# Delta-rule chunks: unrolled, with the state recursion in parts between the next pair's work

### What does this kernel compute?

```python
def step(S, inp):
    qt, kt, vt, gt, bt = inp
    S = S * jnp.exp(gt)[..., None, None]
    v_new = vt - jnp.einsum('bhk,bhkv->bhv', kt, S)
    S = S + bt[..., None, None] * (kt[..., :, None] * v_new[..., None, :])
    o = jnp.einsum('bhk,bhkv->bhv', qt, S)
    return (S, o)
S0 = jnp.zeros((B, H, DK, DV), x.dtype)
_, o = jax.lax.scan(step, S0, (tm(q), tm(k), tm(v), tm(g), tm(beta)))
```

### What does the change do?

The hardware loop becomes straight code for four pairs. The recursion of pair i - 1 is cut into six parts (`from_state`, `solve`, `outputs_and_state`, for each of its two chunks), which stand between the parts of pair i in the program of TensorE, and likewise on ScalarE and VectorE. In `outputs_and_state` the six 32-row products with S come first and the six 128-row products with U after them, in one accumulation per bank. Outputs and `p1` share PSUM bank 6, U and the state update bank 7, so that the levels have banks 0 to 5 to themselves. The transposes rotate over three pairs of banks and are copied by two copies per head (scaled and raw) in place of one. The scaled transposes, `k_to_end`, `AT` and `Y` have two buffers; `em` and `t0` are gone (done in place, or in `bs`). Staging of pair i + 1 stands after level 3 of pair i, that of the first pair ahead of the wait for the masks.

```diff
 def l2_delta_chunks(core, d):
-    kd = s.sb("k_to_end", [P, 2, HK])
-    st = s.sb("staged_T", [DK, H, 8, P])
+    kd = s.sb("k_to_end", [P, 2, 2, HK])
+    sT = s.sb("scaled_T", [DK, 2, H, 4, P])
+    rT = s.sb("raw_T", [DK, H, 4, P])
-    em = s.sb("decays_masked", [P, B, 2, HALF])
-    AT = s.sb("AT", [P, B, 4, P])
-    t0 = s.sb("joined0", [P, B, 4, P])
-    Y = s.sb("Y", [P, B, 4, P])
+    AT = s.sb("AT", [P, 2, B, 4, P])
+    Y = s.sb("Y", [P, 2, B, 4, P])
...
+    def level(i, k, b):
+        return B * LEVELS * i + B * k + b + 1
...
         @block.gpsimd
+            stage(0)
             pool.wait_ge(masks_loaded, 16)
-            with pool.Fori(0, NT // 2) as i:
+            for i in range(PAIRS):
...
+                    if k == 3 and i + 1 < PAIRS:
+                        stage(i + 1)
 
         @block.tensor
         def _(pe):
-            with pe.Fori(0, NT // 2) as i:
+            def from_state(n):
+                i, e = n // 2, n % 2
+                pe.wait_ge(s_done, n + 1)
+                if n:
+                    pe.wait_ge(o_sb, n)
+                for h in range(H):
+                    last = nc.tensor.matmul(ps[:, 6, h * DV:(h + 1) * DV], sT[:, i % 2, h, 2 * e + 1, :],
+                                            S[:, h, :], start=True, stop=True)
+                last.then_inc(p1_ps, 1)
+
+            def solve(n):
+                i, e = n // 2, n % 2
+                if e == 0:
+                    pe.wait_ge(yx_done, level(i, LEVELS - 1, B - 1))
+                pe.wait_ge(r_done, n + 1)
+                for h in range(H):
+                    b, j = place(e, h)
+                    last = nc.tensor.matmul(ps[:, 7, h * DV:(h + 1) * DV], Y[:, i % 2, b, j, :], R[:, h, :],
+                                            start=True, stop=True)
+                last.then_inc(u_ps, 1)
+
+            def outputs_and_state(n):
+                i, e = n // 2, n % 2
+                for h in range(H):
+                    nc.tensor.matmul(ps[:, 6, h * DV:(h + 1) * DV], sT[:, i % 2, h, 2 * e, :], S[:, h, :],
+                                     start=h == 0, stop=False)
+                pe.wait_ge(u_sb, n + 1)
+                for h in range(H):
+                    b, j = place(e, h)
+                    last = nc.tensor.matmul(ps[:, 6, h * DV:(h + 1) * DV], AT[:, i % 2, b, j, :], U[:, h, :],
+                                            start=False, stop=h == H - 1)
+                last.then_inc(o_ps, 1)
+                for h in range(H):
+                    last = nc.tensor.matmul(ps[0:DK, 7, h * DV:(h + 1) * DV],
+                                            kd[:, i % 2, e, h * DK:(h + 1) * DK], U[:, h, :], start=True, stop=True)
+                last.then_inc(sd_ps, 1)
...
-                for e in range(2):
-                    pe.wait_ge(s_done, 2 * i + e + 1)
-                    for h in range(H):
-                        last = nc.tensor.matmul(ps[:, 6, h * DV:(h + 1) * DV], kqT(e, 1, h),
-                                                S[:, h, :], start=True, stop=True)
-                    last.then_inc(p1_ps, 1)
...
-                    for h in range(H):
-                        b, j = place(e, h)
-                        to = slice(h * DV, (h + 1) * DV)
-                        nc.tensor.matmul(ps[:, 4, to], kqT(e, 0, h), S[:, h, :],
-                                         start=True, stop=False)
-                        last = nc.tensor.matmul(ps[:, 4, to], AT[:, b, j, :], U[:, h, :], start=False, stop=True)
-                    last.then_inc(o_ps, 1)
...
+            for i in range(PAIRS):
+                if i:
+                    from_state(2 * i - 2)
+                turn(i)
+                decay_logs(i)
+                if i:
+                    solve(2 * i - 2)
+                products(i)
+                if i:
+                    outputs_and_state(2 * i - 2)
+                turn_first(i)
+                if i:
+                    from_state(2 * i - 1)
+                join(i, 0)
+                if i:
+                    solve(2 * i - 1)
+                join(i, 1)
+                if i:
+                    outputs_and_state(2 * i - 1)
+                for k in range(2, LEVELS):
+                    join(i, k)
+            for n in (NT - 2, NT - 1):
+                from_state(n)
+                solve(n)
+                outputs_and_state(n)
 
         @block.scalar
...
-                    nc.scalar.activation(st[:, h, :, :].rearrange("p a n -> p (a n)"),
-                                         ps[0:DK, 2 * (h % 2):2 * (h % 2) + 2, :].rearrange("p b n -> p (b n)"),
+                    nc.scalar.activation(flat(sT[:, i % 2, h, :, :]), ps[0:DK, 2 * (h % 3), :],
+                                         ACT.Copy).then_inc(st_done, 1)
+                    nc.scalar.activation(flat(rT[:, h, :, :]), ps[0:DK, 2 * (h % 3) + 1, :],
                                          ACT.Copy).then_inc(st_done, 1)
...
         @block.vector
...
+            nc.vector.memset(S[:], 0.0).then_inc(s_done, 1)
+            stage(0)
+            dve.wait_ge(masks_loaded, 16)
+            for i in range(PAIRS):
+                if i:
+                    right_side(2 * i - 2)
+                first(i, 0)
+                first(i, 1)
+                if i:
+                    next_state(2 * i - 2)
+                first(i, 2)
+                if i:
+                    right_side(2 * i - 1)
+                join(i, 0)
+                join(i, 1)
+                if i:
+                    next_state(2 * i - 1)
+                for k in range(2, LEVELS):
+                    join(i, k)
+                    if k == 3 and i + 1 < PAIRS:
+                        stage(i + 1)
+            for n in (NT - 2, NT - 1):
+                right_side(n)
+                next_state(n)
```

More of the change, by code:

```diff
@@ L2231, in l2_delta_chunks @@
     HK = H * DK
+    PAIRS = NT // 2
     LEVELS = 6
@@ L2282, in _, with stage @@
         def _(pool):
-            pool.wait_ge(masks_loaded, 16)
-            with pool.Fori(0, NT // 2) as i:
[L2285 to L2293, removed]
-                        for e in range(2):
[L2295 to L2298, removed]
+            def stage(i):
+                nc.gpsimd.tensor_copy(sg[:, :, 2:4, :].rearrange("p e a n -> p e (a n)"),
+                                      d.nat[:, 2 * i:2 * i + 2, 0:QK]).then_inc(copied, 1)
+                for b in range(2):
+                    nc.gpsimd.tensor_tensor(bm[:, b, :, :], four(d.tri[:, 2, :]),
+                                            d.beta[:, 2 * i + b, 0:4].unsqueeze(2).to_broadcast([P, 4, P]),
+                                            ALU.mult).then_inc(bmask, 1)
+                for e in range(2):
+                    nc.gpsimd.tensor_tensor(bm[:, 2, 2 * e:2 * e + 2, :],
+                                            d.tri[:, 2, :].unsqueeze(1).to_broadcast([P, 2, P]),
+                                            d.beta[:, 2 * i + e, 4:6].unsqueeze(2).to_broadcast([P, 2, P]),
+                                            ALU.mult).then_inc(bmask, 1)
+            stage(0)
+            pool.wait_ge(masks_loaded, 16)
+            for i in range(PAIRS):
                 pool.wait_ge(bmask, 4 * i + 4)
@@ L2318, in _, with turn @@
+            def turn(i):
                 pe.wait_ge(staged, i + 1)
@@ L2320, in _, with decay_logs @@
                 for h in range(H):
[L2321 to L2325, removed]
+                    if h >= 3:
+                        pe.wait_ge(st_done, 2 * (H * i + h - 2))
+                    elif i:
+                        pe.wait_ge(yx_done, level(i - 1, LEVELS - 1, h))
+                    for a in range(4):
+                        for e in range(2):
+                            to = 2 * (h % 3) + a // 2
+                            last = nc.tensor.transpose(ps[0:DK, to, (2 * e + a % 2) * P:(2 * e + a % 2 + 1) * P],
                                                        sg[:, e, a, h * DK:(h + 1) * DK], ident[:])
                     last.then_inc(turned, 1)
+            def decay_logs(i):
                 pe.wait_ge(summed, i + 1)
                 for b in range(B):
[L2330 to L2333, removed]
+                    pe.wait_ge(st_done, 2 * (H * i + b + 4))
                     for j in range(4):
@@ L2338, in _, with products @@
                                      stop=True).then_inc(d_ps, 1)
-                pe.wait_ge(st_done, H * i + H)
+            def products(i):
                 for b in range(B):
@@ L2343, in _, with turn_first @@
                         to = slice(j * P, (j + 1) * P)
-                        nc.tensor.matmul(ps[:, 2 * b, to], kqT(e, 3, h), kqT(e, 3, h), start=True, stop=True)
-                        last = nc.tensor.matmul(ps[:, 2 * b + 1, to], kqT(e, 3, h), kqT(e, 2, h), start=True,
-                                                stop=True)
+                        q, k = rT[:, h, 2 * e, :], rT[:, h, 2 * e + 1, :]
```

(159 more changed lines are left out.)

62 lines of the change are left out of this document (10 added, 52 removed).

### What did one profiled run look like?

The page is one execution under the profiler, slowest core; times in us unless marked ns, Lnnn a source line. Parts: engine busy times, 40 slices in busy tenths (PEclk is TensorE's granted clock), DMA queues, the critical chain, the costliest instruction groups (busy, mean ns, idle before and its releaser), DMA issues. The chain is left out here.

```text
span 4029.8 us, 59505 instructions
## 1 busy us (share of the span) xinstructions
PE 3425.7 (85%) x18336; PEld 2687.8 (67%) x18336; DVE 2462.0 (61%) x4855; ACT 1960.6 (49%) x3926; POOL 1666.5 (41%) x1286
## 2 busy tenths in 40 slices
PE   5788697589888888879986888888888887998979
PEld 4566585268566666658865777756666665887867
DVE  4677554944677777765455333357777776545554
ACT  3777434333566666653333222146666665333333
POOL 1665121922566666632203333156666663221211
PEclk8999898999899999999987777789999999999989
DMA  2000231432111000013310000011100001332222
GB/s 79 18 27 3 83 110 58 141 97 88 54 27 27 22 22 22 21 42 119 109 34 5 0 0 0 10 52 27 28 23 22 22 21 42 119 111 81 88 84 76
DMA packets 81041, 202.86 MB, mean 50 GB/s; under 512 B 16923, under 2 KB 20123, under 8 KB 80662
## 3 DMA queue, kind: packets, MB, share of 16 engines
q1 hardware_dynamic: 80774, 201.26, 16.1%
q10 hardware_dynamic: 144, 0.07, 0.0%
HBM read 171.39 MB, written 4.69 MB: 44 GB/s over the span
## 5 line engine op out<-in xcount | busy, mean ns | idle before, releaser
L1209 POOL TENSOR_TENSOR probs<-probs,row_inverse 128x640 f32<-128x640 f32 (+7 forms) x640 | 733.1, 1147 | 596.4 <-DVE row_inverse L1235 579.0
L548 PE MATMUL psUp<-xnT_part,weights_part 128*128 128x512 f32 x3456 | 839.6, 393 | 3.3 <-POOL weights_part L522 1.3
L548 PEld LDWEIGHTS psUp<-xnT_part,weights_part 128*128 128x128 f32 x3456 | 634.3, 189 | 124.8 <-POOL weights_part L522 3.3
L525 POOL TENSOR_TENSOR weights_part<-weights,weights_part 128x768 fp32r<-128x768 f32 x136 | 250.9, 1848 | 1025.1 <-ACT weights_part L598 1025.1
L1223 DVE TENSOR_REDUCE neg_max<-psS 128x1 f32<-128x640 f32 (+7 forms) x640 | 477.2, 746 | 165.5 <-PE psS L1114 165.0
L1192 ACT ACTIVATE probsT_part<-psT 128x512 fp32r<-128x512 f32 (+1 forms) x960 | 439.9, 489 | 274.0 <-PE psT L1126 272.5
L1250 DVE TENSOR_TENSOR probsT_part<-psT,probsT_part 128x512 fp32r<-128x512 f32 (+1 forms) x960 | 505.2, 551 | 101.5 <-ACT probsT_part L1192 85.1
L1126 PE MATMUL psT<-ident,probs 128*128 128x128 f32 x2880 | 453.0, 280 | 109.1 <-DVE probsT_part L1250 83.7
L1176 ACT ACTIVATE probs<-psS,neg_max 128x640 f32<-128x640 f32 (+7 forms) x640 | 474.2, 741 | 77.1 <-DVE neg_max L1223 72.4
L559 PEld LDWEIGHTS psDown<-weights_part,hidden_part 128*128 128x128 f32 x3456 | 457.9, 195 | 56.3 <-issue 23.3
L559 PE MATMUL psDown<-weights_part,hidden_part 128*128 128x256 f32 x3456 | 468.2, 287 | 31.2 <-DVE hidden_part L709 31.2
(11 more groups left out here) (317 smaller groups left out, 4973.0 us busy)
## 6 DMA issues: line engine op xcount, KB each, us to landing
gates<-gate_rows SPq DMA_DIRECT2D x136, 512.0 KB, 4.0
weights<-in_l_ffn SPq DMA_DIRECT2D x148, 384.0 KB, 4.4
qk_swapped<-qk_raw SPq DMA_DIRECT2D x384, 64.0 KB, 2.0
bc_broadcast<-bc_rows SPq DMA_DIRECT2D x32, 512.0 KB, 4.4
w_group<-in_l_wgroup SPq DMA_DIRECT2D x16, 384.0 KB, 3.2
q_whole<-q_steps SPq DMA_DIRECT2D x32, 128.0 KB
w_o_group<-in_l_wo SPq DMA_DIRECT2D x16, 256.0 KB, 2.7
rope<-in_l_rope SPq DMA_DIRECT2D x2, 1024.0 KB, 5.7
```

What stands on the lines that cost most here:

```text
L525: nc.gpsimd.tensor_tensor(w[1][:, j, :], wt[:, j, :], w[0][:, j, :].bitcast(F32), ALU.subtract).then_inc(w_split, 1)
L548: last = nc.tensor.matmul(psU[:, u % 2, g, :], wp[:, j, g * D + k * P:g * D + (k + 1) * P], xp[:, k, cols(half)], start=n == 0, stop=n == ...
L1209: self.nc.gpsimd.tensor_tensor(self.p[:, n % 4, 0:w], self.p[:, n % 4, 0:w], self.rinv[:, at:at + 1].to_broadcast([P, w]), ALU.mult).then_ ...
```

### What were the times without the change?

| | us |
|---|---|
| median of three runs | 4028.41 (4026.26 to 4034.68) |
| the profiled execution, its time | 4031.66 |
| the profiled execution, its span | 4029.8 |
| the chunk stage in it, from the first to the last instruction on the state | 2149 to 2594 |
| TensorE matmuls busy, whole span | 3425.7 (85%) |
| VectorE busy | 2462.0 (61%) |
| ScalarE busy | 1960.6 (49%) |
| GpSimd busy | 1666.5 (41%) |

### What was predicted before the run?

TensorE was taken to bound the levels, with the recursion a lone chain behind them. Savings of 72 us (weaving), 8 (last recursion) and 3 (start) made 83 off 4028 us; predicted 3944 us, between 3924 and 3966.

### Did it help?

Run time went down by 1.5%.

| | before | changed |
|---|---|---|
| median | 4027.34 us (4 runs, 4019.94 to 4034.68) | 3968.02 us (4 runs, 3956.5 to 3974.33) |
| ratio | | 0.9854, 95% interval 0.9831 to 0.9877 |
| span of the profiled execution | 4029.8 us | 3964.2 us |
| chunk stage in it, clearing of the state to its last update | 444.4 us | 379.7 us |

The kernel is 59 us faster by the medians, where 83 had been forecast; its median lies 2 us above the forecast range. Of these 65.6 us, 64.7 lie in the chunk stage (2149.1 to 2593.5 before, 2142.9 to 2522.6 after). The rest of the kernel, which the change doesn't touch, took 6.2 us less ahead of the stage and 5.3 more behind it; the two cancel, and it is left aside.

A forecast was written before the change was run, and what follows sets the result against it.

The forecast's parts named there:

- TensorE bounds the levels: In a pair's levels of the chunk stage, TensorE is the limit: 42.98 us busy of 45, at clock 0.97.
- the recursion is a chain of waits: Behind each pair's levels, one chain through TensorE, VectorE and ScalarE runs alone for 33.8 us; woven, only engine time remains.
- the last pair keeps its recursion: At the end of the chunk stage, the last of four pairs still runs its recursion alone; three pairs are woven.
- the start gains about 3 us: At the start of the chunk stage, the first staging no longer stands behind a load: 3 us gained.
- the recursion's cost when woven: In three woven pairs, about 10 us are added where 33.8 go: 24 us saved a pair, 72 for three.
- give time back: Across the change, a clock that stays up gives some time back; no size was given.
- the 2.5 us of waiting for staging: Between a pair's recursion and the next pair's first transpose, 2.51 us of staging wait, counted in the 33.8 that go.
- The last recursion: In the last pair, 7.4 us of alternation become two groups of at most 2.82: about 4 us less a chunk, 8 in all.
- The way to a slower kernel: Woven waits stall TensorE in the levels, clock 0.50 doubles 45 us in three pairs: 4080 us; chance of slower 0.02.

### Why was the prediction partly right?

**The main cause of the measured outcome.** The recursion over the state, which had run alone for 33.8 us behind each pair, now runs between the next pair's work. That and the grouping of its 32-row products carry the 59 us. With the recursion put back behind its own pair the kernel took 3993.43 us, a ratio of 0.9934 in place of 0.9854, and the three periods between the first products with the state of the first and the fourth pair took 301.72 us in place of 269.15 (328.10 before). With the 32-row and 128-row products alternating again, woven, they took 283.52. With neither they took 319.46, and the time could not be told from before (0.9991, interval 0.9973 to 1.0008). So weaving and grouping together are 50 of the 59 us that these periods lost, 33 of them the weaving where the grouping is counted first and 36 where it is counted last; the rest of the change is the remaining 8.6.

**Direction and form of the sum: right.** The forecast was that TensorE bounds the levels, that the recursion is a chain of waits which turns into engine time when woven, that the last pair keeps its recursion, and that the start gains about 3 us. The start gained 3.3: from the clearing of the state to the first transpose 8.1 us before (2149.1 to 2157.22), 4.85 after (2142.9 to 2147.75). The forecast sum of 83 us was 64.7 in the profile and 59 by the medians. Of the 18 us that are missing in the profile, 13 lie in the three woven pairs, 3.5 in the last recursion and 1.7 ahead of the first pair's recursion.

**The step that failed, a mis-sized term: the recursion's cost when woven.** The forecast put 10 us of added work where 33.8 had stood: 15.4 us of TensorE for a pair's recursion, less 5.6 that would fill time in which TensorE waits anyway (4.6 for X, and about 1 at the start of a pair for which no row was named). That would save 24 us in each of three pairs, 72 in all. Measured were 58.95: a period went from 109.4 to 89.7 us, and as a pair's own work had been 75.5, the added work is 14.2. Both halves of the term failed. The recursion's groups took 17.4 us of TensorE a pair, and the rest of a period shrank by 3.1 only, from 75.5 to 72.4.

The first half was a price read at the high clock, 1.55 us for a group of twelve passes (the 1.49 for the update was already the price at the low clock; at the high one it takes 0.86). The forecast expected the clock, if anything, to give time back. In the first woven pair it fell to 0.50 (1.2 GHz) at 2242.0 us, in the midst of the 32-row products k k' and k q', and the first chunk's outputs and update took 6.76 us, where the second chunk's, at the high clock, took 3.75. The profile before already shows the clock falling in the same products, 4.6 us behind the first of them.

The second half was the order on VectorE. There the new state stands ahead of the third block, so VectorE stood idle for 5.17 us until that slow update was done, and TensorE then waited 2.48 us for the third block's X (7.7 us of such waits in the three woven pairs; the same pairs had 13.9 before, which the forecast took as filled).

Taking either end away brings the term to about its forecast size. With those products taken over 128 rows, 96 of them zeros, the clock stayed at 1.00 through them and a period took 85.4 us; with the new state added behind the third block it took 85.2; the forecast came to 85.5. That they meet it so closely is partly chance, for these periods still hold waits and staging work which the forecast left out. Both together took 84.3, where two separate losses would give 80.8, so it is for the most part one loss and not two.

**What was left out: staging has its price.** The forecast took the 2.5 us of waiting for staging as gained. It was moved into the levels, where VectorE is not free at that place: the level behind it lasts 9.34 us in place of 8.04 (2210.36 to 2219.70), and the last one 6.13 in place of 5.45 (2219.70 to 2225.83). That is 2.0 us for each of the three pairs that stage a next one. The operations themselves were also slower there: VectorE's six for q and k took 4.7 us (2302.49 to 2307.21, those of the third pair) where they had taken 1.7 (2265.33 to 2267.03, those of the second pair before). The first three of them, 3.9 us, ran while GpSimd multiplied level masks (2302.23 to 2306.19), the other three took 0.9 behind it; that GpSimd's work is the reason is not shown. The 2.0 us are why the first pair's own work, first transpose to first product with the state, went from 76.09 to 78.08 us.

**The last recursion: half of what was forecast.** 8 us were forecast for the two chunks, 4.5 measured (32.2 to 27.7 us). The forecast hid the first of the two groups behind the copy of U. Before, that copy made TensorE wait 0.58 us only, so of the group's 2.82 us no more than that can be hidden: 0.58 + 7.4 became 5.5, about 2.5 a chunk and not 4, and in the first chunk the clock also fell sooner (the solve took 2.73 us in place of 1.82).

**The way to a slower kernel did not occur.** The levels behind the woven parts run at 1.00: level 3 lasts 8.04 us in the woven pairs (2293.05 to 2301.09) as in the kernel before (2211.78 to 2219.82). Only the first level stays partly low, as it did before (24 passes in 4.98 us at 2261.51, and in 4.79 at 2295.21 before; 2.84 at the high clock).

### What carries over to other kernels?

When a chain is woven into other work, price its parts at the clock that the work around them leaves, and read in the profile what the engine does just ahead of them; rows at the high clock gave 15.4 us of work for what took 17.4. A gap is not filled by giving the engine work there as long as the other engine's program order makes the gap's end wait for that very work: look up where in its order each engine takes the result. And a stage moved out of a wait has to be put where its engine has time, or the wait comes back there.

### What did the runs show of the hardware?

TensorE's clock fell while it was busy without a gap: 5.00 of 5.00 us in the window in which it went from 1.00 to 0.50 (mean 0.77), during matmuls over 32 rows, some 2.8 us after the first of them (2239.20 to 2242.0). In the kernel before it fell in the same products too, 4.6 us after the first (2280.96 to 2285.5 in its second pair). With the same products over 128 rows it stayed at 1.00 in the same place, in all three woven pairs, though in one of them it fell 3 us behind the products. The Trainium skill (TensorE: Matmul & The Clock Gate, Part 1, What's actually happening) says that the clock is set by how busy the engine has been of late; here it fell with no wait of the engine since 2219.70, 22 us earlier, so the measurement differs from a reading by idle time alone. What the chip goes by, no run here shows.

A matmul pass over 128 rows cost no more than one over 32: 0.45 us for the four passes of a system in the one (2245.25 and 2245.70 start two of them) and 0.45 in the other at the same clock (2241.08 and 2241.53).

Alternating between 32-row and 128-row matmuls cost TensorE 4.36 us at the high clock for what two groups do in 2.96, and 7.4 us at the low one for 5.5. The Trainium skill (TensorEngine Tiling (Array Packing), Key Properties) says "Mode switching requires drain"; the rows agree with a price for each switch, at both levels of the clock, and do not show the drain itself.
